# Third attention layer of a transformer: single part stores, first band products in the preparation, outputs divided behind the loop

### Which function is being tuned?

```python
qkv = (x @ w_qkv.T).reshape(B, N, 3, H, hd).transpose(2, 0, 3, 1, 4)
q, k, v = (qkv[0] * scale, qkv[1], qkv[2])
attn = jnp.einsum('bhid,bhjd->bhij', q, k)
rp = _rp_bucket(N)                      # clip(j - i, -31, 31) + 31
idx = rp[None, None]
qL = jnp.einsum('bhid,hdm->bhim', q, rpe_k_table)
attn = attn + jnp.take_along_axis(qL, idx, axis=-1)
kL = jnp.einsum('bhjd,hdm->bhjm', k * scale, rpe_q_table)
attn = attn + jnp.swapaxes(jnp.take_along_axis(kL, idx, axis=-1), 2, 3)
attn = jax.nn.softmax(attn, axis=-1)
out = jnp.einsum('bhij,bhjd->bhid', attn, v)
a_t = attn.transpose(2, 3, 0, 1)
S = jax.vmap(lambda a, seg: jax.ops.segment_sum(a, seg, num_segments=NUM_BUCKETS))(a_t, rp)
out = out + jnp.einsum('inbh,hnd->bhid', S, rpe_v_table)
return out.transpose(0, 2, 1, 3).reshape(B, N, C) @ w_proj.T + b_proj
```

### What does the change do?

Queries' and keys' parts are stored once each (three parts instead of six repeated rows), in tensors with the part in front, and each head's loads repeat them (six DMAs instead of two). All four blocks of parts have buffers of their own. The raw keys are stored as they lie. In the preparation the first eight band rounds are made (four and one of queries of heads 0 and 1, three of keys of head 0) in two PSUM banks in turn, head 0's loads are issued there, and GpSimd expands head 0's keys there; seven more query rounds remain ahead of and in steps 0 to 3 of the loop. VectorE widens the value table ahead of the splitting. In the loop ScalarE copies each half head's outputs and row sums to SBUF, and behind the loop VectorE takes two reciprocals and multiplies, sequence by sequence.

```diff
 
+FIRST_ROUNDS = [("q", 0, r) for r in range(4)] + [("q", 1, 0)] + [("k", 0, r) for r in range(KEY_ROUNDS)]
+
+
 def first_queries(t):
...
+    return {-4: (1, 1), -3: (1, 2), -2: (1, 3), 0: (2, 0), 1: (2, 1), 2: (2, 2), 3: (2, 3)}.get(t)
 
...
-    return {"q3": nc.dram_tensor("l2_q3", (P, len(Q_PARTS), T * P), BF16).ap(),
-            "k3": nc.dram_tensor("l2_k3", (P, len(K_PARTS), 2, T * P), BF16).ap(),
...
             "g3": nc.dram_tensor("l2_g3", (2, HEADS, 3, T * P), BF16).ap(),
-            "k32": nc.dram_tensor("l2_k32", (P, HALF, B, N // HALF), F32).ap(),
...
+        def load_raw_keys(sp, h):
+
+            each = N // HALF
+            src = bass.AP(k32.tensor, k32.offset + h * HD * T * P, [[each, HALF], [T * P, HD], [N, B], [1, each]])
+            sp.dma_start(rawk[h % 2][:, :].rearrange("p (b g) -> p b g", b=B), src).then_inc(keys_loaded[h % 2], 16)
...
+        def query_bands(pe, h, r, bank, banks):
+
+            if ROUND["q", h, r] > banks:
+                pe.wait_ge(m["l_ready"], ROUND["q", h, r] - banks)
+            for k in range(4):
+                last = pe.matmul(bank[:, BAND * k:BAND * (k + 1)], q32[:, 4 * r + k, :, :].rearrange("p b j -> p (b j)"),
+                                 tabq[:, h, :], start=True, stop=True)
+            last.then_inc(m["l_ps"], 1)
+
+        def key_bands(pe, h, r, bank, banks):
+
+            pe.wait_ge(m["l_ready"], ROUND["k", h, r] - banks)
...
+        round_bank = lambda n: ps_l if n % 2 else ps_s[0][:, 0, :]
...
-            parts = p.sb("parts", [P, 2, 3, 3, N], BF16)
+            parts = p.sb("parts", [P, B, 3, 3, N], BF16)
...
+                sp.wait_ge(m["pad_ready"], 1)
+                sp.wait_ge(m["ones_ready"], 1)
+                for i in range(2):
+                    sp.dma_start(qs[i][KROWS:FROWS, :], ones3[:, :]).then_inc(head_loaded[i], 16)
+                    sp.dma_start(qs[i][FROWS:, :].rearrange("p (r c) -> p r c", c=P), zero_rows[:, :].unsqueeze(1).broadcast_to([PAD, T, P])).then_inc(head_loaded[i], 16)
+                    sp.dma_start(ks[i][FROWS:, :, :].rearrange("p v (r c) -> p (v r) c", c=P), zero_rows[:, :].unsqueeze(1).broadcast_to([PAD, 2 * T, P])).then_inc(head_loaded[i], 16)
...
+                def store_raw(b):
                     sp.wait_ge(m["base_ready"], 4 * b + 4)
-                    sp.dma_start(k32[:, :, b, :], base[:, b % 2, 2, :].rearrange("p (c g) -> p c g", c=HALF)).then_inc(stored[b % 2], 16)
+                    sp.dma_start(k32[:, b, :], base[:, b % 2, 2, :]).then_inc(k32_stored[b % 2], 16)
+
+                def store_parts(b):
                     sp.wait_ge(m["q_lo"], b + 1)
-                    for first, count, part in Q_ROW_RUNS:
-                        sp.dma_start(q3[:, first:first + count, cols], parts[:, b % 2, 0, part:part + 1, :].broadcast_to([P, count, N])).then_inc(stored[b % 2], 16)
+                    sp.dma_start(q3.rearrange("c p t -> p c t")[:, :, b * N:(b + 1) * N], parts[:, b, 0, :, :]).then_inc(m["q3_stored"], 16)
                     for v in range(2):
                         sp.wait_ge(m["lo_ready"], 2 * b + v + 1)
-                        for first, count in K_ROW_RUNS:
-                            sp.dma_start(k3[:, first:first + count, v, cols], parts[:, b % 2, v + 1, 0:count, :]).then_inc(stored[b % 2], 16)
+                        sp.dma_start(k3.rearrange("c p t -> p c t")[:, :, v * T * P + b * N:v * T * P + (b + 1) * N],
+                                     parts[:, b, v + 1, :, :]).then_inc(m["k3_stored"], 16)
+
+                store_raw(0)
+                blank(0)
+                blank(1)
+                store_raw(1)
+                store_parts(0)
+                store_raw(2)
+                blank(2)
+                blank(3)
+                store_parts(1)
+                store_raw(3)
+                for i in range(2):
+                    sp.wait_ge(k32_stored[i], 16 * (B // 2))
+                sp.wait_ge(m["tab_stored"], 16)
+                load_raw_keys(sp, 0)
+                load_shifts(sp, 0)
+                store_parts(2)
+                sp.wait_ge(m["zeroed"], 16 * (QBAND_RING + 2 * PBAND_RING))
+                sp.wait_ge(m["l_ready"], ROUND["q", 0, 3])
+                sp.dma_start(qband[0][:, 0:ROW], staged[0][:, :, :].rearrange("p a n -> p (a n)")).then_inc(q_stored[0], 16)
+                store_parts(3)
                 sp.wait_ge(m["g_lo"], 1)
                 for b in range(B):
                     sp.dma_start(g3.rearrange("i h a t -> (i h) a t")[:, :, b * N:(b + 1) * N], gparts[2 * HEADS * b:2 * HEADS * (b + 1), :, :]).then_inc(m["g_stored"], 16)
+                sp.wait_ge(q_stored[0], 16)
+                for b in range(B):
+                    sp.dma_start(qb[0][b * GRP:(b + 1) * GRP, :, :].rearrange("p a n -> p (a n)"), skewed(qband[0], b, GRP - 1, -1, ROW)).then_inc(qband_read[0], 16)
+                sp.wait_ge(m["q3_stored"], 16 * B)
+                load_parts(sp, qs[0], q3, 0, head_loaded[0], True)
+                sp.wait_ge(m["k3_stored"], 16 * 2 * B)
+                load_parts(sp, ks[0][:, :, :].rearrange("p v t -> p (v t)"), k3, 0, head_loaded[0], False)
+                sp.wait_ge(m["g_stored"], 16 * B)
+                load_bias_rows(sp, 0)
...
                 sp.dma_start(rv_d.rearrange("h p n -> p h n"), rvd[:, :, :, :].rearrange("p h k n -> p h (k n)")).then_inc(m["rvd_stored"], 16)
...
+                expand(g, 0)
+                band_tables(2, HEADS)
...
+
+                def bases(b):
                     a.wait_ge(m["qk_ps"], 2 * b + 2)
                     if b >= 2:
-                        a.wait_ge(stored[b % 2], 16 * STORES * (b // 2))
+                        a.wait_ge(k32_stored[b % 2], 16 * (b // 2))
                         a.wait_ge(m["res_ready"], 3 * (b - 1))
...
+                copy_z(0)
+                copy_z(1)
+                a.wait_ge(m["t_loaded"], 32)
+                bases(0)
+                copy_z(2)
+                copy_z(3)
+                highs(0)
+                for b in range(1, B):
+                    bases(b)
+                    highs(b)
+                query_evac(a, 0, 0, round_bank(1))
+                query_evac(a, 0, 1, round_bank(2))
                 a.wait_ge(m["gam_ps"], B)
                 a.copy(gparts[:, 0, :], ps_g[:, :]).then_inc(m["gam_ready"], 1)
-                for r in range(4):
-                    a.wait_ge(m["l_ps"], ROUND["q", 0, r])
-                    a.copy(staged[0][:, 4 * r:4 * r + 4, :], ps_l[:, 0:4 * BAND].rearrange("p (a n) -> p a n", n=BAND)).then_inc(m["l_ready"], 1)
+                for kind, h, r in FIRST_ROUNDS[2:]:
+                    (query_evac if kind == "q" else key_evac)(a, h, r, round_bank(ROUND[kind, h, r]))
...
+                    if b == B - 1:
+                        pe.wait_ge(m["base_ready"], 4 * b + 1)
+                        pe.wait_ge(m["tabq_ready"], 1)
+                        query_bands(pe, 0, 0, round_bank(1), 2)
+                        query_bands(pe, 0, 1, round_bank(2), 2)
                     gamma(b)
                     values_of(b)
                     if b + 2 < B:
                         queries_keys(b + 2)
+                query_bands(pe, 0, 2, round_bank(3), 2)
+                query_bands(pe, 0, 3, round_bank(4), 2)
...
+                query_bands(pe, 1, 0, round_bank(5), 2)
+                for r in range(KEY_ROUNDS):
+                    key_bands(pe, 0, r, round_bank(6 + r), 2)
...
-                    q, k, sem = qs[h % 2], ks[h % 2], head_loaded[h % 2]
-                    sp.dma_start(q[0:KROWS, :], q3[h * HD:(h + 1) * HD].rearrange("d c t -> (d c) t")).then_inc(sem, 16)
-                    sp.dma_start(k[0:KROWS, :, :].rearrange("p v t -> p (v t)"),
-                                 k3[h * HD:(h + 1) * HD].rearrange("d c v t -> (d c) (v t)")).then_inc(sem, 16)
-                    src = bass.AP(g3.tensor, g3.offset + h * 3 * T * P, [[T * P, 3], [HEADS * 3 * T * P, 2], [1, T * P]])
-                    sp.dma_start(k[KROWS:FROWS, :, :], src).then_inc(sem, 16)
+                    load_parts(sp, qs[h % 2], q3, h, head_loaded[h % 2], True)
+                    load_parts(sp, ks[h % 2][:, :, :].rearrange("p v t -> p (v t)"), k3, h, head_loaded[h % 2], False)
+                    load_bias_rows(sp, h)
...
-                keys(0)
-                q_load(0)
-                sp.wait_ge(m["ones_ready"], 1)
-                sp.wait_ge(m["pad_ready"], 1)
-                for i in range(2):
-                    sp.dma_start(qs[i][KROWS:FROWS, :], ones3[:, :]).then_inc(head_loaded[i], 16)
-                    sp.dma_start(qs[i][FROWS:, :].rearrange("p (r c) -> p r c", c=P), zero_rows[:, :].unsqueeze(1).broadcast_to([PAD, T, P])).then_inc(head_loaded[i], 16)
-                    sp.dma_start(ks[i][FROWS:, :, :].rearrange("p v (r c) -> p (v r) c", c=P), zero_rows[:, :].unsqueeze(1).broadcast_to([PAD, 2 * T, P])).then_inc(head_loaded[i], 16)
-                head_scores(0)
...
-                expand(0)
```

(119 more changed lines are left out.)

150 lines of the change are left out of this document (42 added, 108 removed).

### What does the profiler show before the change?

One profiled execution on the slowest core, in us unless ns is written; L12 is line 12 of the kernel. 1 busy time (PEld: TensorE's weight loads), 2 busy tenths in 40 slices (PEclk: granted clock), 3 DMA queues, 4 the chain that ended last, 5 costly groups with the idle time before them and its releaser, 6 DMA issues. The chain is left out here.

```text
span 2156.2 us, 46455 instructions
## 1 busy us (share of the span) xinstructions
PE 1767.1 (82%) x16408; PEld 1302.7 (60%) x16408; DVE 1645.9 (76%) x3948; ACT 1065.7 (49%) x2023; POOL 839.3 (39%) x632
## 2 busy tenths in 40 slices
PE   6999983889999875499999568888878489996656
PEld 4777761555656653378888445565554378885434
DVE  5999996777777757789999847999999752225674
ACT  5888862465555421145555325666665233332632
POOL 3000006775555401134544345545554129901111
PEclk9999996899999987689999758999997779998877
DMA  4111102100000000000000185666665150000000
GB/s 123 51 53 56 47 16 76 35 20 19 19 19 19 18 1 6 14 16 23 25 24 12 21 262 147 158 175 168 155 160 131 50 212 21 19 0 7 1 1 23
DMA packets 133849, 129.45 MB, mean 60 GB/s; under 512 B 79797, under 2 KB 110364, under 8 KB 132915
## 3 DMA queue, kind: packets, MB, share of 16 engines
q1 hardware_dynamic: 132754, 126.80, 21.6%
q10 hardware_dynamic: 928, 0.47, 0.1%
HBM read 78.59 MB, written 40.81 MB: 55 GB/s over the span
## 5 line engine op out<-in xcount | busy, mean ns | idle before, releaser
L2848 ACT ACTIVATE l2a_pr<-l2a_ps_s,l2a_nm 128x512 f32<-128x512 f32 x256 | 173.9, 684 | 131.1 <-DVE l2a_nm L2771 131.0
L529 ACT ACTIVATE l0a_pr<-l0a_sm,l0a_nm 128x512 f32<-128x512 f32 x256 | 185.0, 723 | 44.1 <-DVE l0a_nm L398 42.9
L398 DVE CUSTOM_DVE_ANT_0 l0a_sm<-l0a_ps_s,l0a_tb 128x512 f32<-128x512 f32 x256 | 174.8, 684 | 21.5 <-PE l0a_ps_s L613 15.0
L2771 DVE TENSOR_REDUCE l2a_nm<-l2a_ps_s 128x2 f32<-128x1024 f32 x128 | 156.7, 1224 | 4.4
L2778 DVE STREAM_TRANSPOSE l2a_tt<-l2a_pr 128x1024 f32<-128x1024 f32 x128 | 157.9, 1234 | 0.6 <-ACT l2a_pr L2848 0.6
L621 PE MATMUL l0a_ps_p<-top_c_ident,l0a_pr 128*128 128x128 f32 x1024 | 155.5, 274 | 0.0
L1703 POOL TENSOR_TENSOR l1f_h<-l1f_lm,l1f_sg 128x512 f32<-128x512 f32 x72 | 92.9, 1291 | 152.5 <-DVE l1f_lm L1769 75.9
L2102 ACT ACTIVATE l2f_h<-l2f_ps_h 128x512 f32<-128x512 f32 x128 | 76.6, 599 | 132.4 <-PE l2f_ps_h L1615 126.4
L621 PEld LDWEIGHTS l0a_ps_p<-top_c_ident,l0a_pr 128*128 128x128 f32 x1024 | 128.7, 141 | 22.0 <-issue 0.9
L1831 ACT ACTIVATE l1f_csb<-l1f_ps_c,l1f_b3e 128x512 f32<-128x512 f32 x128 | 88.2, 689 | 103.0 <-PE l1f_ps_c L1615 94.9
L2069 DVE SCALAR_TENSOR_TENSOR l2f_acc<-l2f_ps_y,l2f_comb,l2f_acc 128x128 f32<-128x128 f32 x112 | 31.5, 344 | 133.6 <-PE l2f_ps_y L2143 133.6
(11 more groups left out here) (535 smaller groups left out, 5067.5 us busy)
## 6 DMA issues: line engine op xcount, KB each, us to landing
l_qband<-l2a_staged SPq DMA_DIRECT2D x16, 768.0 KB, 5.8
l2a_qb<-l_qband SPq DMA_DIRECT2D x64, 192.0 KB, 3.7
l2a_sb<-l_pband SPq DMA_DIRECT2D x128, 96.0 KB, 2.2
l0a_tb<-l_bias SPq DMA_DIRECT2D x16, 448.0 KB
l2a_ks<-l_k SPq DMA_DIRECT2D x16, 384.0 KB
l_pband<-l2a_pr SPq DMA_DIRECT2D x32, 192.0 KB, 3.5
l_pband<-l2a_pr SPq DMA_DIRECT2D x32, 144.0 KB, 2.0
l2f_upw<-in_L_ffn_up_weights SPq DMA_DIRECT2D x9, 512.0 KB, 11.1
```

What stands on the lines that cost most here:

```text
L398: v.tensor_tensor_reduce(sm[j % 4][:, :], ps_s[j % 2][:, :], tb[slot][:, off:off + N][:, ::-1], -1.0, 3e38, ALU.add, ALU.min, nm[:, j % 4: ...
L529: a.activation(pr[j % 4][:, :], sm[j % 4][:, :], ACT.Exp, bias=nm[:, j % 4:j % 4 + 1], scale=-1.0).then_inc(m["p_ready"], 1)
L2771: v.tensor_reduce(nm[:, g % 2, :], ps_s[g % 2][:, :, :], AX, ALU.max, negate=True).then_inc(m["nm_ready"], 1)
L2848: a.activation(pr[slot][:, 2 * (g % 2) + u, :], ps_s[g % 2][:, u, :], ACT.Exp, bias=nm[:, g % 2, u:u + 1], accum_out=rs[:, n % 2, 2 * (g % ...
```

### How fast was the old version?

| | |
|---|---|
| time before, median of 3 runs | 2152.35 us (2149.32 to 2159.75) |
| the profiled execution | 2157.94 us, span in the trace 2156.2 us |
| granted TensorE clock, mean | 0.898 |
| PE / PEld busy | 1767.1 us (82%) / 1302.7 us (60%) |
| DVE busy | 1645.9 us (76%) |
| ACT busy | 1065.7 us (49%) |
| POOL busy | 839.3 us (39%) |
| preparation of the layer, first instruction to first bias addition | 1219.5 to 1299.0 us |
| steps of the loop, first to last bias addition | 1299.0 to 1686.3 us |

### What did the forecast say?

VectorE, busy 97.73 of 100 us, was taken to bound the loop. Loop -10.5, preparation -5 (10 earlier, about 5 lost again) and +1.3 behind the loop gave -14, rounded to -15: 2137 us, range 2124 to 2148.

### What happened to the run time?

The kernel needs nearly the same time, 0.2% less.

The changed kernel takes 2150.61 us, the kernel before 2156.0 us (medians of 20 runs each, taken together); the ratio is 0.998 with a 95% interval of 0.9972 to 0.9989. That is faster by 5 us, less than 0.5%, and above the predicted range (2124 to 2148). Part of the distance is the base: the 3 runs ahead of the prediction gave 2152.35 us, the 20 give 2156.0. As a ratio, 0.993 was forecast and 0.998 measured.

What follows compares the result with a forecast made beforehand.

Steps and rivals of the forecast that it cites:

- VectorE bounds the loop, so removing 10.9 us of division takes 10.5 us off it.: Third attention layer's loop: VectorE busy 97.73 of 100 us; 32 divisions of 0.34 us removed, about 10.5 us gained.
- a limit by TensorE that halves the loop's gain: Loop limited by TensorE's chain through ScalarE, first steps waiting 8 us longer: about 2156 us; slower was given 0.05.
- Behind the loop, 1.3 us are given back.: Ahead of the first output transposes, a second reciprocal and four multiplications cost about 1.3 us.
- The first combination comes 10 us earlier.: Preparation: single stores, two banks and earlier head 0 loads end the first combination near 1289 instead of 1298.93.
- The 7.45 us of idle time that ScalarE had in the preparation before: Preparation, before one block: ScalarE idle 7.45 us because its buffers waited for the parts' stores.
- About 5 of them are lost again, since TensorE still owes six or seven query rounds.: Loop's first steps: owed query rounds, with head 1's key rounds among them, lose about 5 of the 10 us.
- The forecast's own measure: Loop's first three steps, first to fourth bias addition: 14.7 us before, nearer 18 forecast.
- lighter store traffic: Reason given for rounding the summed change from -14 to -15 us.

### Why was the prediction wrong?

**The outcome and its cause.** 2137 us were forecast, 15 us below the 2152.35 then known; the change brought 5 us (2150.6 against 2156.0, ratio 0.998), all of it from the preparation. With the new preparation alone the kernel took 2146.8 us (ratio 0.9963); with the divisions alone moved behind the loop it took 2156.3 us (ratio 1.0007, interval 0.9993 to 1.0021), no gain at all. The main cause of the small outcome is a wait that taking the division off VectorE uncovered: in 12 to 13 of 28 half heads TensorE runs at its lower clock level behind VectorE's band transpose, delivers the next scores late, and VectorE waits up to 1.08 us for them. There the division had been hidden; only in the half heads at the upper level was it worth its price.

**"VectorE bounds the loop, so removing 10.9 us of division takes 10.5 us off it." This is the step that failed.** The division did stand on a 98% busy engine, and its 0.34 us per half head were read correctly. But the step took a busy share for a limit that holds in every half head. TensorE runs its program in order: once in four steps it waits for VectorE's band transpose (0.54 to 2.57 us before and after), then makes relative and value products, and only then the next scores. At the upper clock level (granted clock 1.00) these scores still came at least 0.56 us early without the division, and a half head got shorter by the full 0.37 us, from 11.93 to 11.56. At the lower level (0.50 to 0.69 in the 3 us behind the transpose; relative products of up to 1.08 us instead of 0.63) they came late, and with the division gone a half head got longer, from 12.32 to 12.56 us. VectorE's waits for scores rose from 3.8 to 11.3 us, every one of them at the lower level, and steps 8 to 127 got 2.9 us shorter, not 9.3.

That the order is the other half of it is shown by changing it and the division in turn: with the scores made ahead of the relative products, moving the division took these steps from 353.6 to 344.2 us, the full 9.4, though the lower level was still there in 10 to 13 half heads; with the scores behind, from 359.2 to 355.9. The busy share of VectorE (97.73 of 100 us) had shown an engine almost without gaps, not one without a second chain just as long behind it. Two signs stood in the trace of before and were passed over: a granted clock of 0.91 in that same stretch, and 3.8 us of waits for scores in the loop with the division still in it. The forecast did name a limit by TensorE that halves the loop's gain, but as the unlikely way to a slower kernel, and through ScalarE, not through the clock.

**"Behind the loop, 1.3 us are given back."** Right: from the last reciprocal to the first output addition it took 5.33 us against 4.03, and 5.32 with the divisions alone. In the changed kernel's profile the end was 4.1 us longer, of which 2.5 lie ahead of the last reciprocal. From step 127 to there TensorE's granted clock was 0.65, against 0.72 before and 0.86 with the divisions alone moved, which had no such delay; a kernel with the old division and only the order of the scores changed (0.64) had a delay of 2.1 us at that place as well. That speaks against the division as its cause.

**"The first combination comes 10 us earlier."** Right in kind and too low, 13.7 us in the first addition (13.2 with the preparation alone). Single stores, two banks and early loads brought it together; no run tells them apart. The 7.45 us of idle time that ScalarE had in the preparation before were put down to the parts' stores, though the row names no engine or DMA that ended them; in the changed kernel no such gap stands ahead of a block of queries.

**"About 5 of them are lost again, since TensorE still owes six or seven query rounds."** The mechanism is right as far as the runs go: with those seven rounds also made in the preparation nothing was given back, step 8 came 11 us earlier than in the changed kernel, and the kernel took 2141.2 us (ratio 0.9936). The size is loose: 8.2 us in the changed kernel's profile, 4.4 with the preparation alone and 2.2 with the idle time filled, all three with the same rounds in these steps. The forecast's own measure held (17.6 us from the first to the fourth addition, 18 forecast), but 18 instead of 14.7 is 3.3 us, not 5, and the rest of the loss came behind the fourth addition. In the changed kernel the lower clock level lasted into step 6 (0.50 from 1280 to about 1316 us), and with the seven rounds gone it also ended earlier, so that rounds and clock are not separated. Whether holding the clock up would help was tried with idle time filled by extra matmuls and not answered: behind 4.61 us without work the loop's first round was at the lower level again.

**The sum.** For the preparation 5 us less were forecast, and alone it brought 8 to 9 less; for the division 9.2 less, and alone it brought 0.6 us more by the medians (between 1.5 less and 4.5 more by its interval). The whole miss, and more, is the division. The terms add to -14.2; the step from there to -15, for lighter store traffic, was not worked out, and no run shows it by itself.

### What carries over to other kernels?

A busy share of 98% says that shortening this engine's work helps until the next chain ends last, and tells nothing of how near that is. It is also an average over stretches in which the partner runs at either of its clock levels. Before counting a removed instruction at full price, look at what the partner engine does in that very time, once in a stretch at each level: where it waits in order for this engine and then has long work ahead of the result that comes next, the removed time turns into a wait at the lower level (here 0.56 us early at the one, up to 1.08 us late at the other). The cure was an order, not less work: put the product that the bounding engine needs next ahead of the one that waits.

### What did the runs show of the hardware that was not expected?

In the loop, the granted clock of TensorE fell to 0.50 behind some band transposes and stayed at 1.00 behind others, with the same instructions and, in the changed kernel, 1.50 us of idle time ahead of either kind: 12 or 13 of 29 in each of the six kernels with the old order. At the loop's start it stayed at 0.50 for some 36 us (1280 to 1316 us, changed kernel), of the first 30 of which TensorE was busy 26.47.

That start also differed between single executions of the same instructions: steps 0 to 8 took 36.7 us in the changed kernel and 32.8 with the division put back, though no division falls into them, and 30.7 with the idle time of the preparation filled; the clock between 1300 and 1310 us was 0.50, 0.88 and 1.00. So milestones of one profile can be off by 4 to 6 us there, as much as the effect that was looked for. Only the timed runs settle a size, and differences that repeat over several profiles: waits for scores in steps 8 to 127 of 11.2, 11.3, 10.7 and 10.1 us in the four kernels without the division in the loop and with the old order of scores, 4.2 and 2.8 in the two with it.
